# Respreading the last recurrent window and turning two loops of the last feed-forward

## What was changed

The last recurrent window gets its own order on every engine: one whole feed-forward tile stands in each half step, and value tiles 2 and 3 stand behind the last candidate product. In `final`, cond and gate run with the input tile k as the outer loop, so that they wait for one split input tile at a time, with all four sums open until the last k. The ReLU of key goes to the free buffer `rproj` instead of `raw`, and stands between the gate's input tiles on ScalarE. VectorE's order in `final` stays as it was. On GpSimd the four residual additions of the last recurrent window come behind the last `keep`.

```diff
+            def last_window(g):                       # TensorE
+                q = g - 1
+                reset_update(g, 0)
+                attn(q)
+                hidden_proj(g)
+                candidate(g, 0)
+                cond(q, 0, every)
+                reset_update(g, 1)
+                cond(q, 1, every)
+                candidate(g, 1)
...
+                candidate(g, 6)
+                value(q, 0, every)
+                reset_update(g, 7)
+                value(q, 1, every)
+                candidate(g, 7)
+                value(q, 2, every)
+                value(q, 3, every)
...
+            def final_cond(q):
+                home = rows_of(homes[HOME["cond"]])
+                for m in every:
+                    arrived("cond", HOME["cond"], m, q, True)
+                for k in every:
+                    pe.wait_ge(xs_ready, tiles(q, k))
+                    for m in every:
+                        if k == 0:
+                            pe.wait_ge(taken["attn"], tiles(q, m))
+                        mm = passes(ps[m][:, :], home, a_parts, k, m, k == 0, k == KT - 1)
+                        if k == KT - 1:
+                            mm.then_inc(acc["cond"], 1)
+
+            def final_gate(q):
+                home = rows_of(homes[HOME["w_h"]])
+                for m in every:
+                    pe.wait_ge(home_in[HOME["w_h"]][m], 16)
+                for k in every:
+                    pe.wait_ge(xr_ready, tiles(q, k))
+                    for m in every:
+                        if k == 0:
+                            pe.wait_ge(taken["key"], tiles(q, m))
+                        mm = passes(ps[m][:, :], home, x_parts, k, m, k == 0, k == KT - 1)
+                        if k == KT - 1:
+                            mm.then_inc(acc["gate"], 1)
 
             def final(q):
                 attn(q, gru=False)
-                for m in every:
-                    cond(q, m, every, gru=False)
+                final_cond(q)
                 for k in every:
                     key(q, k, every, last=True)
-                for m in every:
-                    gate(q, m, every, last=True)
+                final_gate(q)
                 for m in every:
                     value(q, m, every, last=True)
...
-            window(WINDOWS - 1, proj=False)
+            last_window(WINDOWS - 1)
             final(WINDOWS - 1)
...
+            def final_relu(q, m):                     # ScalarE
+                act.wait_ge(acc["key"], tiles(q, m))
+                act.activation(rproj[:, m], ps[m][:, :], ACT.Relu).then_inc(taken["key"], 1)
...
             def final(q):
...
                 for m in range(KT):
                     prev_gate(q, m)
                     hi_xr(q, m)
+                    if m > 0:
+                        final_relu(q, m - 1)
                 keep_last(q)
-                for m in range(KT):
-                    relu(q, m)
-                for m in range(KT):
-                    hi_kact(q, m)
+                final_relu(q, KT - 1)
+                for m in range(KT):
+                    hi_kact(q, m, rproj)
...
+            def last_window(g):                       # GpSimd
...
+                keep(g, 6)
+                keep(g, 7)
+                for m in range(KT):
+                    residual(q, m)
...
+            def last_window(g):                       # VectorE, its end
...
+                candidate_pre(g, 7)
+                take_value(q, 1)
+                blend(g, 7)
+                take_value(q, 2)
+                take_value(q, 3)
```

More of the change, by code:

```diff
@@ L431, in update_proj, with cond @@
                     by_rows("zproj", rows_of(homes[HOME["w_z"]]), x_parts, m, range(KT))
-            def cond(q, m, ks, gru=True, first=False):
+            def cond(q, m, ks, first=False):
                 if ks[0] == 0:
@@ L436, in cond @@
                         pe.wait_ge(xs_ready, tiles(q, KT - 1))
[L437 to L440, removed]
+                    pe.wait_ge(taken["hproj"], tiles(q + 1, m))
                     if not first:
-                        arrived("cond", HOME["cond"], m, q, not gru)
+                        arrived("cond", HOME["cond"], m, q)
                 by_rows("cond", rows_of(homes[HOME["cond"]]), a_parts, m, ks)
@@ L457, in key, with gate @@
                     mm.then_inc(key_used, 1)
-            def gate(q, m, ks, gru=True, first=False, last=False):
-                home = HOME["w_h"] if last else HOME["gate"]
+            def gate(q, m, ks, first=False):
+                home = HOME["gate"]
                 if ks[0] == 0:
@@ L464, in gate @@
                     pe.wait_ge(taken["key"], tiles(q, m))
-                    if last:
-                        pe.wait_ge(home_in[home][m], 16)
-                    elif not first:
+                    if not first:
                         arrived("gate", home, m, q)
@@ L481, in _, with window @@
             front, back, every = range(0, 2), range(2, KT), range(KT)
-            def window(g, proj=True, first=False):
+            def last_window(g):
[8 more added lines that the diff above has]
+                candidate(g, 1)
+                cond(q, 2, every)
+                reset_update(g, 2)
+                cond(q, 3, every)
+                candidate(g, 2)
+                key(q, 0, every)
+                reset_update(g, 3)
+                key(q, 1, every)
+                candidate(g, 3)
+                key(q, 2, every)
+                reset_update(g, 4)
+                key(q, 3, every)
+                candidate(g, 4)
+                gate(q, 0, every)
+                reset_update(g, 5)
+                gate(q, 1, every)
+                candidate(g, 5)
+                gate(q, 2, every)
+                reset_update(g, 6)
+                gate(q, 3, every)
+                candidate(g, 6)
[5 more added lines that the diff above has]
+                value(q, 3, every)
+            def window(g, first=False):
                 q = g - 1
@@ L534, in window @@
                 reset_update(g, 7)
-                if proj:
-                    reset_proj(g + 1, every)
+                reset_proj(g + 1, every)
                 candidate(g, 7)
-                if proj:
-                    update_proj(g + 1, every)
+                update_proj(g + 1, every)
+            def final_cond(q):
[22 more added lines that the diff above has]
+                            mm.then_inc(acc["gate"], 1)
             def final(q):
                 attn(q, gru=False)
-                for m in every:
-                    cond(q, m, every, gru=False)
+                final_cond(q)
                 for k in every:
                     key(q, k, every, last=True)
-                for m in every:
-                    gate(q, m, every, last=True)
+                final_gate(q)
                 for m in every:
@@ L692, in relu, with hi_kact @@
                 act.activation(raw[:, m], ps[m][:, :], ACT.Relu).then_inc(taken["key"], 1)
-            def hi_kact(q, m):
-                split_hi(a_parts, raw, relu_sq, kact_hi, q, m)
+            def final_relu(q, m):
+                act.wait_ge(acc["key"], tiles(q, m))
+                act.activation(rproj[:, m], ps[m][:, :], ACT.Relu).then_inc(taken["key"], 1)
+            def hi_kact(q, m, src=raw):
+                split_hi(a_parts, src, relu_sq, kact_hi, q, m)
             def take_gate(q, m):
@@ L790, in window @@
                 reset_gate(g, 6)
-                if proj:
-                    split_x(g + 1, 0)
-                    split_x(g + 1, 1)
+                split_x(g + 1, 0)
+                split_x(g + 1, 1)
                 update_gate(g, 6)
-                if proj:
-                    split_x(g + 1, 2)
-                    split_x(g + 1, 3)
+                split_x(g + 1, 2)
+                split_x(g + 1, 3)
                 tanh(g, 6)
+                reset_gate(g, 7)
+                update_gate(g, 7)
@@ new lines, in window @@
+                tanh(g, 7)
+            def last_window(g):
+                q = g - 1
+                reset_gate(g, 0)
+                update_gate(g, 0)
+                take_attn(q, 0)
+                take_attn(q, 1)
+                hi_xs(q, 0)
+                take_attn(q, 2)
+                hi_xs(q, 1)
+                take_attn(q, 3)
+                hi_xs(q, 2)
+                hi_xs(q, 3)
+                tanh(g, 0)
+                prev_key(q, 0, False)
+                reset_gate(g, 1)
+                hi_xk(q, 0)
+                update_gate(g, 1)
+                prev_key(q, 1, False)
+                tanh(g, 1)
+                hi_xk(q, 1)
+                prev_gate(q, 0)
+                prev_key(q, 2, False)
+                reset_gate(g, 2)
+                hi_xk(q, 2)
+                update_gate(g, 2)
+                prev_gate(q, 1)
+                prev_key(q, 3, False)
+                tanh(g, 2)
+                hi_xr(q, 0)
+                hi_xk(q, 3)
+                prev_gate(q, 2)
```

(138 more changed lines are left out.)

## The computation

```
def step(h, xs):
    z = sigmoid(xzt + h @ U_z + vz)
    r = sigmoid(xrt + h @ U_r + vr)
    hh = tanh(xht + r * h @ U + vh)
    return (1.0 - z) * h + z * hh
x = x + block_cumsum(gru(cond_1024, x) @ W.T + bias)     # attn
y = ((x * ys) @ weight) * d                              # cond
xr = mu_r * y + (1 - mu_r) * y_prev
xk = mu_k * y + (1 - mu_k) * y_prev
out = x + sigmoid(xr @ W_r.T) * (square(relu(xk @ W_k.T)) @ W_v.T)   # gate, key, value
```

## Baseline

| | |
|---|---|
| time, median of 3 runs | 2067.02 us (2066.3 to 2068.48) |
| profiled execution, its own time | 2064.13 us |
| its span | 2062.3 us |
| PE (TensorE) busy | 1994.8 us, 97% of the span |
| DVE (VectorE) busy | 1252.1 us, 61% |
| ACT (ScalarE) busy | 566.6 us, 27% |
| POOL (GpSimd) busy | 467.9 us, 23% |
| chain that ended last | PE 91%, DVE 5%, ACT 1% |
| one ACT pass over 128x512 in `final` (`prev_key`, at 2024.20 us) | 0.73 us |

### One profiled run, no edit

One profiled execution on the slowest core, in us unless ns is written; L12 is line 12 of the kernel. 1 busy time (PEld: TensorE's weight loads), 2 busy tenths in 40 slices (PEclk: granted clock), 3 DMA queues, 4 the chain that ended last, 5 costly groups with the idle time before them and its releaser, 6 DMA issues.

```text
span 2062.3 us, 56196 instructions
## 1 busy us (share of the span) xinstructions
PE 1994.8 (97%) x24576; PEld 1631.3 (79%) x24576; DVE 1252.1 (61%) x2160; ACT 566.6 (27%) x1071; POOL 467.9 (23%) x449
## 2 busy tenths in 40 slices
PE   7869899999999999999999999999999999999988
PEld 6667778878788887878878787887878888787866
DVE  3666656556475765656566475655647576565653
ACT  2322313223141322313132131322314132231323
POOL 0130421304032040312204032130403204031221
PEclk9979999999999999999999999999999999999999
DMA  7211452524445252443625345252444525244431
GB/s 285 107 57 48 165 164 87 184 80 136 132 129 180 68 168 95 144 144 102 194 65 158 109 135 164 85 182 83 135 132 129 180 67 168 95 145 143 135 113 61
DMA packets 81710, 265.58 MB, mean 129 GB/s; under 512 B 9185, under 2 KB 9313, under 8 KB 78946
## 3 DMA queue, kind: packets, MB, share of 16 engines
q1 hardware_dynamic: 81506, 262.32, 39.4%
HBM read 232.93 MB, written 29.36 MB: 127 GB/s over the span
## 4 chain that ended last, share of the span: by engine, by line
PE 91%; DVE 5%; ACT 1%; issue 1%; DMA 1%; POOL 0%; SPq 0%; DVEq 0%; ACTq 0%; POOLq 0%
PE ps L345 22%; PE ps L347 21%; PE ps L346 21%; PE ps_r L352 9%; PE ps_c L352 9%; PE ps_z L352 8%; DVE hist L1004 1%; DVE work L1001 1%; DVE yy L1077 1%; DMA stage_c<-raw_value 0%; PE ps_z L557 0%; DVE raw L1065 0%; ACT home L717 0%; DMA stage_ab<-raw_c_z 0%; DVE x_parts L1033 0%
## 5 line engine op out<-in xcount | busy, mean ns | idle before, releaser
L345 PE MATMUL ps<-x_parts,home 128*128 128x512 f32 x1024 | 413.1, 403 | 12.5 <-DVE home L1130 5.3
L347 PE MATMUL ps<-x_parts,home 128*128 128x512 f32 x1024 | 401.8, 392 | 0.0
L346 PE MATMUL ps<-x_parts,home 128*128 128x512 f32 x1024 | 400.7, 391 | 0.0
L920 POOL TENSOR_TENSOR work<-work 128x256 f32<-128x256 f32 x127 | 103.0, 811 | 1290.5 <-ACT work L640 1290.5
L640 ACT ACTIVATE work<-work 128x256 f32<-128x256 f32 x254 | 106.0, 417 | 758.4 <-DVE work L973 758.4
L345 PEld LDWEIGHTS ps<-x_parts,home 128*128 128x128 f32 x1024 | 194.0, 189 | 52.0 <-issue 9.1
L352 PEld LDWEIGHTS ps_r<-hist,w_u_r 128*128 128x128 f16 x6096 | 189.0, 99 | 51.6 <-issue 27.7
L347 PEld LDWEIGHTS ps<-x_parts,home 128*128 128x128 f32 x1024 | 193.7, 189 | 42.4
L346 PEld LDWEIGHTS ps<-x_parts,home 128*128 128x128 f32 x1024 | 194.3, 190 | 38.1
L352 PE MATMUL ps_r<-hist,w_u_r 128*128 128x64 f16 x6096 | 204.2, 195 | 16.2 <-DVE hist L1004 14.2
L352 PEld LDWEIGHTS ps_c<-rh_parts,w_u_h 128*128 128x128 f16 x6096 | 187.5, 99 | 40.6 <-issue 34.5
(11 more groups left out here) (118 smaller groups left out, 2984.2 us busy)
## 6 DMA issues: line engine op xcount, KB each, us to landing
home<-kept_cond SPq DMA_DIRECT2D x60, 512.0 KB, 4.6
home<-kept_key SPq DMA_DIRECT2D x60, 512.0 KB, 4.7
home<-kept_gate SPq DMA_DIRECT2D x60, 512.0 KB, 3.9
home<-kept_value SPq DMA_DIRECT2D x60, 512.0 KB, 3.9
home<-kept_w_r SPq DMA_DIRECT2D x56, 512.0 KB, 4.2
home<-kept_w_z SPq DMA_DIRECT2D x56, 512.0 KB, 3.9
raw<-x SPq DMA_DIRECT2D x64, 256.0 KB, 4.3
x<-x SPq DMA_DIRECT2D x64, 256.0 KB, 5.3
```

The lines of the kernel that those rows point to most:

```text
L345: pe.matmul(ps_tile, w(0, k, m), data[:, 0, k], start=first, stop=False, **group)
L346: pe.matmul(ps_tile, w(0, k, m), data[:, 1, k], start=False, stop=False, **group)
L347: return pe.matmul(ps_tile, w(1, k, m), data[:, 0, k], start=False, stop=last, **group)
L920: pool.tensor_tensor(kept, zg, state, ALU.mult).then_inc(zh_done, 1)
```

## Expected

TensorE, 97% busy, was taken as the bound. VectorE's serial chain from cond starting 3.8 us earlier, with losses added, gave -3.8 + 1.0 + 0.6 + 0.7, about -1.5 us: 2065.5 us, range 2062 to 2069.5 us.

## Timing with the edit

The edit hardly moved the run time (+0.15%).

The changed kernel takes 2070.22 us (median of 20 runs, 2068.3 to 2072.84) against 2067.22 us before (20 runs): ratio 1.0015, 95% interval 1.0008 to 1.0022, so 3.0 us slower. The two traces therefore differ by 7.7 us, more than the times do.

A forecast was written before the change was run, and what follows sets the result against it.

The forecast's parts named there:

- the size of the reload: Last window: later value tiles delay the residual's store and reload, about 1 us by estimate; 3 us in the slower case.
- cond's wait of 3.8 us: Before the last cond: TensorE waits 3.8 us for the split input; the input tile as outer loop covers it.
- the four sums finish together: Last cond: first sum complete after about 13 of 16 parts instead of 4; VectorE's chain starts after 20.0 us, formerly 19.44.
- covering the waits around the last candidate: Last recurrent window: two value tiles behind the last candidate cover the 3.6 us state wait and more, about 4.4 us together.
- faster matmuls: First product after the state wait: it took 12.72 us against 11.03 us each for gate and value; 1.7 us to gain.
- forecast 1.3 us: Behind VectorE's first reading of cond: 0.6 us lost to ReLU and gate's loop, 0.7 us to slowed matmuls in key.
- the forecast 0.6: Behind the chain: interleaved ReLU passes add about 2 us, gate's outer loop returns 2 us at most; about 0.6 us lost.

## Review

### Why the prediction was wrong

**The forecast was 2065.5 us, slightly faster; the kernel became 3.0 us slower (2070.2 against 2067.2).** The main cause is the combination of a late reload of the residual input and the turned loop of the last cond. Taking away either one takes the loss away: with the residual input in a buffer of its own, so that it waits for no store, the changed kernel takes 2065.7 us, and with cond's old loop it takes 2066.8 us. The turned loop alone, put into the kernel before, takes 2064.7 us.

**The step that failed is the size of the reload.** The prediction put the delay of storing and reloading the residual at "about 1 us by estimate", and had the turned loop cover cond's wait of 3.8 us for its split input. In the trace the stores of the finished tiles begin 0.55 us after the last product by the state has begun, instead of 8.9 us before it, because the SyncE issues them behind key loads that wait for the value tiles now moved to the end. (GpSimd finishes the last of these tiles only at 1994.50 us, and no run parts the order of the queue from the later tiles.) Store and load take 6.30 and 3.74 us in sequence, and the first reloaded tile is used 10.7 us after that product began, just as it ends. Cond, the next product, then waits 3.8 us, as long as the wait that the turned loop was to remove. Behind the wait 13 matmuls follow each other by 0.43 us instead of 0.23 us (granted clock 0.56 from 2005 to 2010 us), which costs 2.8 us: with the wait filled by unused matmuls the first sum came 9.15 us after cond's start instead of 11.9 us, and the kernel took 2068.8 us, 1.4 us less. In the traces the late reload thus cost 6.6 us, not 1 us; with the buffer of its own VectorE's first reading of cond came 6.8 us sooner. The time gained 4.5 us by it; in the trace, 2.3 us more were spent behind that reading.

The Trainium skill, "DMA: Bandwidth & Descriptors", section "Anatomy of one DMA — SWDGE (gpsimd) path", says that DMA engines do not wait on semaphores and that such a wait is done by the issuing sequencer before dispatch. This store is issued by the SyncE, and its trace agrees: the first finished tile was ready about 1987.2 us, and its store was issued at 1992.83 us, behind the key load.

**That the four sums finish together was right, and so was its price.** The prediction put VectorE's first reading of cond at 13 of 16 parts of cond, 20.0 us after the last product by the state begins, if the input is early; with the buffer of its own it came after 19.4 us. With the late input and slow matmuls those 13 parts took 11.9 us in the changed kernel, against 5.5 us for the four parts of the old loop behind the same late reload. That is why the old loop, which started cond 4.1 us later, read the first sum 2.3 us sooner.

**The gain ahead of it came in part.** 4.4 us were expected from covering the waits around the last candidate, and 1.7 us from faster matmuls. The last recurrent window, up to its last product by the state, became 2.5 us shorter (105.5 to 103.0 us), and that product took 10.5 us instead of 12.7 us. Of the 1.9 us that are missing, 1.6 us went to a wait for the state of step 4, counted from 0, where the step's VectorE operations met GpSimd's squares and the split behind them (VectorE, then GpSimd):

```profile
1956.69 1.15 DVE L1141 SCALAR_TENSOR_TENSOR hist<-work 128x256 f16<-128x256 f32 x1
1959.12 1.30 DVE L1148 TENSOR_TENSOR hist<-work,hist 128x256 f16<-128x256 f32 x1
```

```profile
1954.33 4.40 POOL L1025 TENSOR_TENSOR raw<-raw 128x512 f32<-128x512 f32 x4
1958.69 1.44 POOL L1033 TENSOR_TENSOR a_parts<-raw,a_parts 128x512 fp32r<-128x512 f32 x1
```

The same two operations take 0.43 us with GpSimd idle, in the step that updates the state from 1937.00 us. Where the kernel before had one and a half feed-forward tiles between the candidate and reset products in most steps (18 matmuls), the changed one has one tile (12), too little work to cover that. The Trainium skill, "SBUF — State Buffer", section "SBUF: two separate sides", says that VectorE operations with two SBUF inputs and GpSimd operations that read SBUF lock each other out of a shared port; the two operations above, 0.7 and 0.9 us longer beside GpSimd, agree.

**Behind the first reading the loss was 1.9 us, forecast 1.3 us.** From VectorE's first reading of cond to its last of value it grew from 45.3 to 47.1 us (45.26 and 47.13). With cond's old loop it was 45.8 us, so the gate's turned loop and the interleaved ReLU cost about 0.5 us together, near the forecast 0.6; neither was put back alone. Gate still waits 2.6 us there: its first input tile needs the ReLU of key's second and third sums, which stand on ScalarE behind the mixing of gate's third and fourth tile. The other 1.3 us come from key: VectorE empties cond's four sums one per 3.6 us, key waits for them, and the ReLU of key's first sum, which is complete at 2038.25 us, stands on ScalarE ahead of the mixing of gate's third tile. In the kernel before with cond's turned loop alone the same waits inside key cost nothing there (45.3 us), as no ReLU stood in that path.

**That the kernel with the buffer of its own comes to 2065.7 us, near the forecast 2065.5, is luck in part.** Its last window gained 2.5 us and not 4.4, and behind the first reading its trace lost 4.2 us (45.3 to 49.5) and not 1.3.

**The terms were read from one favourable execution.** The profiled one took 3.1 us less than the median of the kernel before. Its cond ran at full rate behind a wait of 3.8 us; unused matmuls in that wait still made the kernel before 3.4 us faster (2063.95 us, ratio 0.9983, 0.9974 to 0.9992). The prediction counted the wait as lost time; that in most executions the wait also cost clock is inferred from this gain and from the granted clock, which averaged 0.9884 with the wait filled and 0.9867 before, and was not seen in a trace.

### What to carry to other kernels

Before moving the last consumer of a buffer later, follow that buffer's whole round (last use, store, reload, first use) along the issuing queue, including the unrelated transfers that stand ahead of it. A loop that opens all sums at once begins sooner but delivers its first result late. Here it made the kernel before slightly faster, where its input was early (2064.7 us, ratio 0.9989), cost 3.4 us in the changed kernel, where its input was late (2070.2 against 2066.8 us), and made no difference that shows there once the input was early (2065.7 against 2065.3 us). When TensorE must wait, price the slowed matmuls behind the wait, and take more than one profile before trusting that a wait had none.

### What the runs showed of the hardware

A wait of 3.76 us in the kernel before was followed by matmuls at full rate, and one of 3.77 us in the changed kernel by 13 matmuls 0.43 us apart, the lower of the two levels (1.2 against 2.4 GHz): the length of the wait alone does not tell. The product ahead of the wait had itself been slowed in the first (granted clock 0.57 from 1990 to 1995 us) and had run at full clock in the second. Nor does the code around the wait tell: a wait of 2.51 us ahead of the last gate was followed by full rate in the kernel before, and by six matmuls 0.43 us apart in the same kernel with the earlier wait filled.

The Trainium skill, "TensorE: Matmul & The Clock Gate", section "What's actually happening", says that the number of slowed matmuls at a kernel's start differs from run to run of the same kernel. The two gates show such a difference near a kernel's end, in two kernels that are the same from cond on; no run here shows it at a start.

Filling a wait of 3.8 us with 30 matmuls whose results nobody reads made a kernel that is 97% busy on TensorE 0.17% faster (2063.95 against 2067.38 us).
